# Moving the turning of the exponentials to the end of the odd slots, and the row maxima ahead of the hinges

## The diff under test

In the odd slots the four turned exponentials are now the last of the slot's jobs, on TensorE and ScalarE alike; in the even slots they stay first. ScalarE copies both score tiles at the start of every slot. VectorE no longer makes half of a slot's hinges ahead of the maxima: they all come behind them (the first hinge of a pair, `first_hinge`, stays ahead), and so do the reciprocals. Two output jobs go from slot 2 to slot 4, one job for the values from slot 4 to slot 5, and an addition of rows from slot 3 to slot 5.

```diff
@@ turns(i, t)
             jobs = []
-            if 0 <= i < NPAIR:
-                jobs += [("T", i, 4 * t + x, "act") for x in range(4)]
...
             elif t == 2:
-                jobs += [("P", i + 2, x, "act") for x in (0, 1)] + [("out", i - 1, x, "act") for x in (2, 3) if i % 2 == 0]
+                jobs += [("P", i + 2, x, "act") for x in (0, 1)]
             elif t == 3:
                 jobs += [("P", i + 2, x, "act") for x in (2, 3, 4, 5)]
             elif t == 4:
-                jobs += [("bc", i, 0, "act"), ("V", i + 2, 1, "act")]
+                jobs += [("bc", i, 0, "act")] + [("out", i - 1, x, "act") for x in (2, 3) if i % 2 == 0]
             elif t == 5:
-                jobs += [("tab", i + 2, x, "act") for x in range(4)]
+                jobs += [("tab", i + 2, x, "act") for x in (0, 1)] + [("V", i + 2, 1, "act")] + [("tab", i + 2, x, "act") for x in (2, 3)]
...
+            turned = [("T", i, 4 * t + x, "act") for x in range(4)]
+            jobs = jobs + turned if t % 2 else turned + jobs
             return [j for j in jobs if 0 <= j[1] < NPAIR]
@@ ScalarE
             for i, t in slots:
-                jobs = [j for j in turns(i, t) if j[3] == "act"]
-                turned, others = [j for j in jobs if j[0] == "T"], [j for j in jobs if j[0] != "T"]
                 n = i * T + t + 1
                 more = 0 <= n < NPAIR * T
-                if more:
-                    copy(n, 0)
-                if more and t % 2 == 0:
-                    copy(n, 1)
-                for j in turned[:2]:
-                    turned_exps(j)
-                if more and t % 2:
-                    copy(n, 1)
-                for j in turned[2:]:
-                    turned_exps(j)
-                for j in others:
-                    other(j)
+                for e in range(2 if more else 0):
+                    copy(n, e)
+                for j in turns(i, t):
+                    turned_exps(j) if j[0] == "T" else other(j)
                 if more:
                     exps(n)
@@ VectorE, hinge_slot
-                here = 0 if m == 0 else (len(some) + 1) // 2
+                here = 0
                 for n in some[:here] if part == 0 else some[here:]:
                     hinge(pair, n)
@@ VectorE
             for i, t in slots:
                 pair, m = (i + 2, 0) if t == T - 1 else (i + 1, t + 1)
                 hinge_slot(pair, m, 0)
-                if t == 3 and 0 <= i < NPAIR:
-                    recips(i, 0)
-                if t == 7 and 0 <= i < NPAIR:
-                    recips(i, 1)
                 if t == 5 and 0 <= i < NPAIR:
                     normalise(i, 0)
                 if t == 1 and 0 <= i - 1 < NPAIR:
                     normalise(i - 1, 1)
                 n = i * T + t + 1
                 if 0 <= n < NPAIR * T:
                     maxima(n)
+                if t == 3 and 0 <= i < NPAIR:
+                    recips(i, 0)
+                if t == 7 and 0 <= i < NPAIR:
+                    recips(i, 1)
                 hinge_slot(pair, m, 1)
...
-                if t == 3 and 0 <= i - 1 < NPAIR and i % 2 == 0:
+                if t == 5 and 0 <= i - 1 < NPAIR and i % 2 == 0:
                     add_rows(i - 1, 1)
```

## The computation

```python
def _cope(q, sim, pos_emb):
    G = sigmoid(sim)
    P = flip(cumsum(flip(G, -1), -1), -1)
    P = minimum(P, T_MAX - 1)                      # T_MAX = 64
    E = einsum('bnc,ct->bnt', q, pos_emb)
    w = P - floor(P)
    return w * take(E, ceil(P)) + (1 - w) * take(E, floor(P))

sim = einsum('bid,bjd->bij', q, k) * scale
sim = sim + _cope(q, sim, pos_emb)
attn = softmax(sim, axis=-1)
out = einsum('bij,bjd->bid', attn, v)
return out.reshape(...) @ Wout + b_out
```

## Where the time went without the edit

| | before |
|---|---|
| time, median of 3 runs | 4645.0 us (4640.03 to 4655.18) |
| time of the profiled execution | 4650.56 us |
| its span | 4648.6 us |
| TensorE busy with matmuls | 3912.6 us (84%) |
| VectorE busy | 3514.4 us (76%) |
| ScalarE busy | 2424.8 us (52%) |
| hinges, multiply (L1087), busy | 1137.2 us |
| hinges, add (L1092), busy | 1136.3 us |
| row maxima (L1103), busy / idle before them | 603.6 / 104.7 us |
| turned exponentials (L717), TensorE busy / idle before them | 539.9 / 126.0 us |

### One profiled run, no edit

The page is one execution under the profiler, slowest core; times in us unless marked ns, Lnnn a source line. Parts: engine busy times, 40 slices in busy tenths (PEclk is TensorE's granted clock), DMA queues, the critical chain, the costliest instruction groups (busy, mean ns, idle before and its releaser), DMA issues. The chain is left out here.

```text
span 4648.6 us, 54736 instructions
## 1 busy us (share of the span) xinstructions
PE 3912.6 (84%) x21448; PEld 2475.2 (53%) x21448; DVE 3514.4 (76%) x3216; ACT 2424.8 (52%) x4159; POOL 183.9 (4%) x212
## 2 busy tenths in 40 slices
PE   7998459998999998999999899999899874099991
PEld 3433335655565665655656565565656554056661
DVE  3667399999999999999999999999999964000002
ACT  3455236566666666666666666666666662011110
POOL 2000000000000000000000000000000000500005
PEclk9999679888999988999989899998989996599996
DMA  2000200000000000000000000000000000222213
GB/s 58 1 10 10 69 8 5 5 5 5 6 19 4 6 6 5 5 18 7 4 7 5 5 6 18 7 5 5 5 5 10 1 3 1 86 77 72 72 45 117
DMA packets 86670, 94.19 MB, mean 20 GB/s; under 512 B 19936, under 2 KB 75168, under 8 KB 86432
## 3 DMA queue, kind: packets, MB, share of 16 engines
q1 hardware_dynamic: 76576, 61.53, 4.3%
q0 software_dynamic: 9856, 29.37, 1.9%
HBM read 61.52 MB, written 29.36 MB: 20 GB/s over the span
## 5 line engine op out<-in xcount | busy, mean ns | idle before, releaser
L1092 DVE TENSOR_TENSOR f<-f,tmp 128x2560 f32<-128x2560 f32 (+10 forms) x704 | 1136.3, 1614 | 24.2
L1087 DVE SCALAR_TENSOR_TENSOR tmp<-p,tab 128x2560 f32<-128x2560 f32 (+10 forms) x704 | 1137.2, 1615 | 14.6
L895 ACT ACTIVATE exT<-bank 128x512 f32<-128x512 f32 x1024 | 544.6, 609 | 289.5 <-PE bank L717 289.5
L1103 DVE TENSOR_REDUCE nmx<-sx 128x1 f32<-128x1024 f32 x512 | 603.6, 1210 | 104.7 <-ACT sx L903 100.9
L717 PE MATMUL bank<-ident,ex 128*128 128x128 f32 x4096 | 539.9, 277 | 126.0 <-ACT exT L895 112.8
L703 PE MATMUL score<-k,q 64*128 64x512 f32 x2048 | 597.5, 702 | 54.9 <-DVE f L1092 54.3
L910 ACT ACTIVATE ex<-sx,nmx 128x1024 f32<-128x1024 f32 x512 | 582.1, 1144 | 36.2 <-DVE nmx L1103 36.2
L717 PEld LDWEIGHTS bank<-ident,ex 128*128 128x128 f32 x4096 | 448.0, 141 | 223.0 <-issue 188.3
L903 ACT ACTIVATE sx<-score 128x1024 f32<-128x1024 f32 x512 | 509.7, 1022 | 88.1 <-PE score L706 86.4
L731 PE MATMUL pv<-exT,values 128*64 128x256 f32 x4096 | 472.3, 383 | 7.7 <-DVE prod L1114 6.9
L703 PEld LDWEIGHTS score<-k,q 64*128 64x128 f32 x2048 | 215.4, 219 | 296.9 <-issue 281.7
(11 more groups left out here) (171 smaller groups left out, 4209.2 us busy)
## 6 DMA issues: line engine op xcount, KB each, us to landing
w<-in_L_ffn_w SPq DMA_DIRECT2D x16, 1024.0 KB, 10.9
x<-sorted_rows SPq DMA_DIRECT2D x8, 1024.0 KB, 6.2
sorted_results<-y POOLq DMA_DIRECT2D x8, 1024.0 KB, 10.9
turned_rows<-hT SPq DMA_DIRECT2D x4, 1024.0 KB, 4.3
saved_rows<-rows SPq DMA_DIRECT2D x1, 4096.0 KB, 13.9
hT<-turned_rows SPq DMA_DIRECT2D x4, 1024.0 KB, 5.5
wqk<-in_L_attn_Wq SPq DMA_DIRECT2D x32, 128.0 KB, 2.2
wqk<-in_L_attn_Wkv SPq DMA_DIRECT2D x32, 128.0 KB, 2.4
```

Of the source, the lines that this page charges most:

```text
L895: nc.scalar.activation(exT[:, e, 4 * h:4 * h + 4, t % 2 * P:(t % 2 + 1) * P], w[:, :].rearrange("p (k q) -> p k q", k=4), ACT.Copy).then_i ...
L1087: chain.link(nc.vector.scalar_tensor_tensor(line.rearrange("p (c r) -> p c r", r=PER), p2[:, a0:a1, :, :].rearrange("p a t r -> p (a t) r" ...
L1092: last = nc.vector.tensor_tensor(part, part, line, ALU.add)
L1103: nc.vector.reduce_max(nmx[:, pair % 2, t, e:e + 1], sx[e][:, :], AX, negate=True).then_inc(s_max, 1)
```

## Forecast, written ahead of the run

VectorE was taken to bound the attention stage, TensorE close behind. Waits of 3.05 us a pair saved, less 1 us of new waiting, gave 2 us, times 32 pairs about 66 us: 4579 us predicted, range 4535 to 4645.

## Timing with the edit

Change in run time: -0.63%.

The changed kernel takes 4616.36 us (median of 4 runs, 4615.52 to 4618.68) against 4644.81 us for the kernel before; the ratio is 0.9937, 95% interval 0.9919 to 0.9954. It is faster by 28 us, less than half of what was forecast.

A forecast was written before the change was run, and what follows sets the result against it.

The forecast's parts named there:

- VectorE bounds the stage and its work stays as it is, so only its waits can go: Attention stage: VectorE worked 554.02 of 582 us, TensorE 532.93; VectorE's work was to stay, only its idle time could go.
- The waits of the odd slots, for the second copied tile and ahead of the reciprocals, nearly vanish: VectorE in odd slots: waits for copied scores (55.1 us in 23 pairs) and ahead of reciprocals (15.1 us) should nearly vanish.
- the 3.05 us a pair that were written off: VectorE's waits for copied scores and ahead of the reciprocals, 3.05 us a pair, 98 us over 32 pairs, counted as saved.
- Over half of TensorE's waits for PSUM banks go: TensorE's waits for turned exponentials' banks (81.0 us) and the tables' (28.9 us): over half to go, no gain by itself.
- New waiting costs VectorE about 1 us a pair: Maxima at a slot's start want copies earlier against the end of the hinges; about 1 us a pair of new waiting charged.
- a margin of a few microseconds: TensorE's slack between the end of the hinges and the next pair's copied scores, a few microseconds, used up now and then.
- Its case against itself: TensorE late in most slots, then waiting for hinges at pair's end; 4.5 us replace 3.05 a pair, about 4691 us; slower 0.11.

## Looking back

### Why the prediction was wrong

The direction was right: faster, by 0.6%. The size was not: 4579 us were forecast for the likeliest case, 4616.36 us were measured, 28 us gained instead of 66.

- *VectorE bounds the stage and its work stays as it is, so only its waits can go.* Right in the main. Of the 27.8 us that 30 pairs became shorter, 18.9 us are waits of VectorE and 8.3 us its busy time, and the kernel in which nearly all its waits were taken away (4.1 us left in a stretch of 2326 us) was the fastest, 4539.95 us.
- *The waits of the odd slots, for the second copied tile and ahead of the reciprocals, nearly vanish.* Those did: the 15.1 us ahead of the reciprocals and 27.1 us at second tiles, both in 2326 us, are gone. But the 3.05 us a pair that were written off took in more. Of the 55.1 us of waits for copies, 28.0 us stood at the first tile of a slot, and 19.0 us (at either tile) at the first scores of a pair, where the waiting then grew.
- *Over half of TensorE's waits for PSUM banks go.* Right: they fell from 195.6 us to 70.8 us in 2326 us.
- *New waiting costs VectorE about 1 us a pair.* This is the term that failed; it was set too small. Over 30 whole pairs VectorE waited 93.9 us before and 75.0 us after, 3.13 and 2.50 us a pair, so that 0.63 us a pair of waiting went and not 2 us. Of the 61.1 us that it waited in 2326 us, 45.1 us stand at the first scores of a pair and 9.9 us one slot later.
- *The reason given for it: TensorE has a margin of a few microseconds there, which stretches of lower clock use up now and then.* Half right. The low clock does make the first scores late: with TensorE kept busy until just ahead of them, the waits there and one slot later fell from 55.0 to 12.0 us. But it came at every change of pairs in the stretch and not now and then, because TensorE itself stood still there, 8.7 us a pair, waiting for the last hinge; and the margin at full clock was 0.4 us, not a few.

The main cause of the measured outcome: the new order of TensorE and ScalarE saves time, and VectorE's new order gives more than half of it back, mostly at the change from one pair to the next. With VectorE's old order put back the kernel took 4584.61 us (ratio to the kernel before 0.9855), with the whole change 4616.36 us (0.9937). In 2326 us VectorE's waits are 25.4 us with the old order, all at the first scores of a pair, and 61.1 us with the new one; 29.6 of the 35.7 us between them stand at the first scores of a pair and one slot later. The last hinges stand behind the maxima of their slot (half of them in the old order, all of them in the new), so the last hinge ends only when the slot ends. The next pair's first scores wait for it, and VectorE has only 4.1 us of other work until it wants those scores copied. In the kernel before, TensorE came there just in time, and the scores took 2.74 us in every pair. Now scores and copy take longer than the 4.1 us: TensorE has just been idle for 7.3 to 10.1 us, its granted clock is at or near 0.50, and the scores take 4.8 to 5.15 us. So VectorE waits 1.8 to 1.9 us in every pair, and in every second pair 0.5 to 1.2 us more a slot later. When the hinges of only the slot before were put ahead of its maxima, so that the sum is ready two reductions (2.34 us) earlier against the next slot, VectorE's waits fell from 61.1 to 4.1 us and the time to 4539.95 us, although TensorE still stood idle and its clock still fell. When instead TensorE was kept busy up to the wait, its clock stayed up at 17 of 23 changes of pairs, and the time fell to 4584.19 us; the clock then fell in a middle slot of most pairs, and 25.7 us of waits stood there.

The prediction named the hinges that "the next pair's scores await". The numbers for the margin were at hand: 4.1 us of first hinge against 2.7 us of scores and 1.0 us of copy leave 0.4 us, which holds at full clock and not at half. What its forecast missed is that a TensorE that no longer waits for banks would wait there instead, long enough for its clock to fall. Its case against itself did name that wait, but as what follows when TensorE comes late in most slots. With the whole change TensorE does not: only 6.1 of the 61.1 us of VectorE's waits stand away from the change of pairs.

Such lateness is what VectorE's new order makes without TensorE's part: that order alone, on the kernel before, took 4823.4 us (ratio 1.0368), with 201.7 us of waits for copied scores in 2326 us.

### What to carry to other kernels

When a change gives an engine a lead, ask at which handover it will spend that lead, and whether what follows directly there has enough cover at half of TensorE's clock. In a ring of engines with fixed orders, put first in a slot what another engine waits for: in the slot ahead of a new pair that was the last hinges, and this single exception was worth more (76 us) than the whole change (28 us). Whether the maxima gain by standing first in the other slots is not shown: with half of the hinges ahead of them again, VectorE waited at the first scores of a pair alone, and that order together with the exception was not run. Idle time and a low clock on the engine that is ahead cost next to nothing where the slow work is started early enough: the fastest kernel had 171.0 us of such idle time in 2326 us, and 4.1 us of waits on VectorE.

### What the runs showed of the hardware

With TensorE kept busy by added matmuls up to the first scores of a pair, the gap ahead of these scores was nearly the same in two pairs, and the clock was not. After 2.54 us (scores at 1745.01) the matmuls of the scores took 3.52 us; after 2.50 us (scores at 1943.99) they took 1.99 us, the time at full clock:

```profile
1943.99 1.99 PE L703 MATMUL score<-k,q 64*128 64x512 f32 x8 [2.50 <-DVE f L1086]
```

So a gap of that length sometimes ends in the lower clock and sometimes not, in one and the same program; the gaps of 10.08 us in the changed kernel and of 9.01 us in the fastest one both did.

In the same program the clock also fell where TensorE had hardly stood still. In a stretch of 6.50 us it worked 5.84 us at 1.00, and in the 6.75 us right behind, in which it worked 6.66 us, the granted clock was 0.50. The matmuls of both stretches took 13.70 us; in 17 of 23 pairs of the changed kernel the same ones ran at 1.00 and took 10.9 us.
